# Taking the sum of the first mixture's results into the projection, block by block

## The chip, the cores and the metric

The kernel runs on one core of one Trainium2 chip. It is one program of some 88,600 executed instructions on five engines: TensorE (PE, matmuls; PEld is its weight load), VectorE (DVE), ScalarE (ACT), GpSimd (POOL) and SyncE (SP, which here issues most of the transfers). Every engine works through its own instructions in the order in which they were written, and engines meet through semaphores. The metric is the time on the device in microseconds; lower is better.

## The reference

The program is a small graph network on 6250 nodes of 256 features (100,000 edges): a graph convolution, a mixture of experts, a graph attention layer, a second mixture. The change lies between the first mixture and the attention. What is computed there, in short:

```python
# first mixture: each node goes to its 2 best of 6 experts, share-weighted
x = x + routing_weights[:, 0:1] * result_of_choice_0 + routing_weights[:, 1:2] * result_of_choice_1
# attention layer: normalise every node's 256 features, project them with a 256 x 256 matrix,
# and form 4 + 4 logits of each node out of the projection
n = (x - mean(x)) / sqrt(var(x) + 1e-5)
h = n @ W                                  # 256 -> 4 heads x 64
a_src, a_dst = sum(h * att_src), sum(h * att_dst)
```

Here the logits are taken as eight more columns of the weights, so that one product of width 264 gives both (`w_raw[:, :, D:WIDTH]`).

## The kernel before

The nodes stay in SBUF all the time as `a.nodes`, 49 tiles of 128 nodes by 256 features, handled as 7 blocks (`NB`) of 7 tiles (`BT`). The program is a row of stages; a stage (`Stage`) frees its semaphores at its end and lets all engines meet at a barrier. There is no scheduler: what an engine does, and in which order, is what its function in the stage says.

The experts leave the two results of each node in a DRAM table, `results`. Then come the two stages of this case.

**The sum (`add_results`, line 1671).** SP brings the results block by block (two transfers of 896 KB a block, the first and the second choice) into a ring of three buffers, `got`. VectorE adds them: per tile and choice one instruction (L1705) that multiplies the result with the node's share and adds it to the node, 98 in all. The second mixture ends with the same function.

**The projection (`project`, line 1718).** VectorE first takes statistics of all 49 tiles (L1810), aggregates them (L1813), and prepares the inverse variance (L1815, L1816); ScalarE takes one square root over all (L1777). Then VectorE and ScalarE prepare the weights: the eight columns (L1820, L1824), and a split of the weights into a high and a low part (L1779, L1827). Then a loop over the 7 blocks runs on every engine. Within a block the tiles go in pairs, `PAIRS = [(0, 1), (2, 3), (4, 5), (6,)]`, with two buffers of each kind. For pair j:

- VectorE normalises the tiles (`norm`, L1837),
- TensorE transposes them into PSUM (`turn_pair`, L1864),
- ScalarE rounds them to the high part (`f_hi`, L1799), VectorE subtracts it for the low part (`f_lo`, L1846),
- TensorE multiplies: three products (high-high, high-low, low-high), 12 matmuls for two tiles (L1879),
- ScalarE copies the 260 and 4 columns out (`copy_h`, L1788 and L1789),
- when a block is copied, SP stores it (L1762, L1764).

VectorE's order in a block is norm(0), norm(1), then f_lo(0), norm(2), f_lo(1), norm(3), f_lo(2), f_lo(3). ScalarE copies the products of pair j-1 after it has rounded pair j.

Of the kernel before, what the change touches and what calls it, by code (L numbers as in the profile page):

```python
# [12 lines left out]
P = 128  # L13
N = 6250
E = 100000
D = 256
# [31 lines left out]
class Arena:  # L48


    def __init__(self, nc, stack):
# [3 lines left out]
        self.degree = sb("degree", [P, NT])  # L55
        self.ident = sb("ident", [P, P], F32)
# [924 lines left out]
class Routed:  # L981


    def __init__(self, nc, stack, name, moe):
        sb = lambda n, shape, dtype=F32: stack.enter_context(nc.sbuf_tensor(f"{name}_{n}", shape, dtype))
        ng, ne, nl = groups_of(moe) + 4, moe.experts, moe.hidden + 1
        self.w_hi = sb("w_hi", [P, ne, nl, KD, D], mybir.dt.float32r)
        self.w_lo = sb("w_lo", [P, ne, nl, KD, D], mybir.dt.float32r)
        self.share = sb("share_all", [P, NT, 2])
        self.group_expert = sb("group_expert", [P, ng])  # L990
        self.group_expert_id = sb("group_expert_id", [P, ng], I32)
        self.group_row_id = sb("group_row_id", [P, ng], I32)
        self.bias_raw = sb("bias_raw", [P, moe.hidden, D])
        self.out_bias = sb("out_bias", [P, ne, D])


def route(nc, a, r, name, moe):
# [12 lines left out]
    with Stage(nc, f"{name}_route") as st:  # L1010
# [191 lines left out]
        def _(dve):  # L1202
# [38 lines left out]
            def pick(b):  # L1241
# [24 lines left out]
                share = r.share[:, b * BT:(b + 1) * BT, :]  # L1266
# [404 lines left out]
def add_results(nc, a, r, name, out=None):  # L1671

    with Stage(nc, f"{name}_sum") as st:
# [6 lines left out]
        @block.sync  # L1680
        def _(sp):
            for b in range(NB):
                if b >= 3:
                    sp.wait_ge(both_added, (b - 2) * BT)
                for c in range(2):
                    sp.dma_start(got[:, b % 3, c, :, :], results[c][:, b * BT:(b + 1) * BT, :]  # L1686
                                 ).then_inc(got_in[b % 3], 16)
            if out is not None:
                rows = out.rearrange("(t p) d -> p t d", p=P)
                for b in range(NB):  # L1690
                    sp.wait_ge(both_added, (b + 1) * BT)
                    sp.dma_start(rows[:, b * BT:(b + 1) * BT, :], a.nodes[:, b * BT:(b + 1) * BT, :]
                                 ).then_inc(stored, 16)
                sp.wait_ge(stored, 16 * NB)

        @block.vector
        def _(dve):
            for b in range(NB):
                dve.wait_ge(got_in[b % 3], 32 * (b // 3 + 1))
                for c, ready in ((0, first_added), (1, both_added)):  # L1700
                    for t in range(b * BT, (b + 1) * BT):
                        if c:
# [3 lines left out]
                                                 scalar=r.share[:, t, c:c + 1], in1=x, op0=ALU.mult, op1=ALU.add  # L1706
# [3 lines left out]
def mix(nc, a, name, moe, w, out=None):  # L1710
    with ExitStack() as stack:
# [3 lines left out]
        add_results(nc, a, r, name, out)  # L1715


def project(nc, a, w):


# [5 lines left out]
    with Stage(nc, "proj") as st:  # L1726
# [4 lines left out]
        terms = st.sbuf("terms", [P, KD, 2, D])  # L1731
        stats = st.sbuf("stats", [P, NT, 6])
# [11 lines left out]
        spare_cleared, stored = st.sem("spare_cleared"), st.sem("stored")  # L1744
        block = st.stack.enter_context(nc.Block())
        node = lambda t: a.nodes[:, ds(t, 1), :].rearrange("p o d -> p (o d)")

        def blocks(eng, body):
            with eng.Fori(0, NB) as b:
                body(b)  # L1750

        @block.sync
        def _(sp):
            sp.dma_start(w_raw[:, :, 0:D], w["L1_gnn_W"].rearrange("(k p) n -> p k n", p=P)).then_inc(weights_in, 16)
            for i, name in enumerate(("L1_gnn_att_src", "L1_gnn_att_dst")):
                sp.dma_start(att[:, i, :], w[name].to_broadcast([P, D])).then_inc(weights_in, 16)
            rows = a.projected_dram.ap().rearrange("(t p) d -> p t d", p=P)
            logits = a.logit_dram.ap().rearrange("(t p) d -> p t d", p=P)
# [7 lines left out]
            blocks(sp, store)  # L1766
# [8 lines left out]
        def _(act):  # L1775
            act.wait_ge(var, 1)
            act.activation(moments[:, :, 3], moments[:, :, 2], ACT.Sqrt).then_inc(scale, 1)  # L1777
            act.wait_ge(w_complete, 1)
            act.activation(w_hi[:, :, :], w_raw[:, :, :], ACT.Copy).then_inc(w_hi_ready, 1)  # L1779
            act.wait_ge(spare_cleared, 2)  # L1780

            def tiles(b):
# [10 lines left out]
                for j, ts in enumerate(PAIRS):  # L1793
# [6 lines left out]
                    if j:  # L1800
                        copy_h(j - 1)
                copy_h(NPAIR - 1)

            blocks(act, tiles)

        @block.vector
        def _(dve):
            o = Order(dve, own)
            for t in range(NT):
                o.mark(dve.bn_stats(stats[:, t, :], a.nodes[:, t, :]))  # L1810
            o.wait_apart(settled)
            for t in range(NT):
                o.mark(dve.bn_aggr(moments[:, t, 0:2], stats[:, t, :]))  # L1813
            o.wait()
            o.link(dve.tensor_scalar(moments[:, :, 2], moments[:, :, 1], EPS, None, ALU.add))  # L1815
            dve.reciprocal(moments[:, :, 2], moments[:, :, 2]).then_inc(var, 1)  # L1816
# [11 lines left out]
            dve.wait_ge(scale, 1)  # L1828

            def tiles(b):  # L1830
                def norm(j):
# [3 lines left out]
                    for k, t in enumerate(PAIRS[j]):  # L1835
                        at = ds(b * BT + t, 1)
                        last = dve.tensor_scalar(normed[:, j % 2, k, :], node(b * BT + t), moments[:, at, 0:1].rearrange("p o d -> p (o d)"),  # L1837
                                                 moments[:, at, 3:4].rearrange("p o d -> p (o d)"), ALU.subtract, ALU.mult)
                    last.then_inc(normed_ready, 1)

                norm(0)
                norm(1)
                for j, ts in enumerate(PAIRS):
# [4 lines left out]
                    if j + 2 < NPAIR:  # L1848
                        norm(j + 2)

            blocks(dve, tiles)

        @block.tensor
        def _(pe):
# [28 lines left out]
            blocks(pe, tiles)  # L1883
# [536 lines left out]
def program(nc, aps):  # L2420
    with ExitStack() as stack:
# [6 lines left out]
        mix(nc, a, "mix0", first_mixture(aps), aps)  # L2428
# [6 lines left out]
        mix(nc, a, "mix1", second_mixture(aps), aps, out=aps["out"])  # L2435
# [46 lines left out]
```

## Time and profile before

| what | us |
|---|---|
| median of three runs | 4346.43 (4345.36 to 4347.86) |
| the profiled execution, its own time | 4344.95 |
| its span, first to last instruction | 4343.1 |
| the sum and the projection, first transfer to the first one of the next stage (2070.53 to 2211.38) | 140.85 |

In the views, times are us from the start of the span. A row of the timeline has a start, a length, the engine, the line of the kernel, the operation and what it writes and reads; "x4" says that four instructions are merged, and the brackets at its end give the idle time of the engine just before and what ended it. A row of windows has the stretch and its length, then the busy time (and count) of PE, PEld, DVE, ACT and POOL, and at last the clock that TensorE was granted (1.00 is 2.4 GHz, 0.50 is 1.2 GHz), the share of the transfer engines that was busy, and GB/s.

### The profile page before, as it was taken

To read this page: it belongs to the slowest core of one execution; us is meant where nothing else is said; L and a number is where in the kernel's file an instruction comes from. 1 tells how busy PE (TensorE), PEld (TensorE's weight loads), DVE (VectorE), ACT (ScalarE), POOL (GpSimd) and SP (SyncE) were. 2 spreads that over 40 slices of the span, in tenths; PEclk is the share of its full clock that TensorE was granted. 3 is DMA by queue.
4 is the path that set the end of the run, shared out by engine and by line. 5 is a ranking of instruction groups with operands and counts; after the bars stand their busy time and mean duration, and the time that the engine had idled before them with its cause. 6 is when DMAs were issued, how large, how long until landed. Compare 5 with 4: busy or idle time off the path is not lost. (4 is left out here: it accounts for less than half of the span.)

```text
span 4343.1 us, 88599 instructions
## 1 busy us (share of the span) xinstructions
PE 3132.5 (72%) x16197; PEld 2451.0 (56%) x16198; DVE 2720.6 (63%) x7982; ACT 1477.9 (34%) x3632; POOL 2517.0 (58%) x2504
## 2 busy tenths in 40 slices
PE   2666776765999954899267740999999999834782
PEld 1444443443777743898266640767676777634782
DVE  5333333333788876455779982677777777786555
ACT  1333333333555532565122210222222222212561
POOL 3777777775445436233047765777777777526341
PEclk6777778777999965899699985899999999955996
DMA  5333333333000023232420001333333333223346
GB/s 185 104 105 105 105 105 105 104 105 121 8 13 14 14 64 131 86 97 80 141 53 3 3 3 31 97 98 97 97 97 97 97 97 98 78 61 127 112 125 213
DMA packets 260085, 377.75 MB, mean 87 GB/s; under 512 B 94738, under 2 KB 194343, under 8 KB 259756
## 3 DMA queue, kind: packets, MB, share of 16 engines
q0 software_dynamic: 105312, 262.64, 21.2%
q1 hardware_dynamic: 154700, 114.32, 9.4%
q8 instruction: 24, 0.39, 0.0%
q14 instruction: 49, 0.40, 0.0%
HBM read 295.16 MB, written 81.08 MB: 87 GB/s over the span
## 5 line engine op out<-in xcount | busy, mean ns | idle before, releaser
L458 POOL DMA_INDIRECT att_rows<-projected,att_picked x782 | 781.6, 999 | 316.9 <-issue 223.0
L563 PE MATMUL agg_part<-agg_rows,agg_hot 128*128 x1760 | 682.1, 528 | 320.7 <-ACT agg_rows L513 144.5
L458 POOL DMA_INDIRECT agg_rows<-normed,agg_picked x782 | 745.2, 953 | 283.0 <-issue 216.8
L563 PEld LDWEIGHTS agg_part<-agg_rows,agg_hot 128*128 128x128 f32 x1760 | 402.7, 253 | 599.8 <-issue 548.6
L513 ACT ACTIVATE agg_rows<-agg_rows,agg_group_weight 128x256 f32<-128x256 f32 x782 | 354.9, 501 | 667.8 <-DMA agg_rows<-normed,agg_picked 667.8
L535 DVE TENSOR_TENSOR sums<-sums,agg_part 128x257 f32 x440 | 186.6, 424 | 630.9 <-PE agg_part L563 629.4
L2366 PE MATMUL att_part<-att_weighted,att_hot 128*128 128x260 f32 x1760 | 494.6, 404 | 0.2 <-DVE att_weighted L2314 0.2
L1496 POOL DMA_INDIRECT results<-mix_experts_result,mix_experts_result_id x220 | 213.8, 972 | 373.3 <-DVE mix_experts_result L1588 339.4
L2314 DVE TENSOR_TENSOR att_weighted<-att_rows,att_weighted 128x512 f32<-128x512 f32 x440 | 306.1, 696 | 175.0 <-issue 175.0
L2349 PEld LDWEIGHTS att_ps_logit<-att_table,att_hot_turned 128*128 128x128 f32 x1760 | 241.9, 192 | 269.0 <-issue 267.8
L2370 PE MATMUL att_ps_warm<-att_warm,att_ident 128*128 128x512 f32 x880 | 365.1, 496 | 0.0
L2349 PE MATMUL att_ps_logit<-att_table,att_hot_turned 128*128 x1760 | 276.3, 262 | 82.2 <-DVE att_z L2306 51.0
L1995 POOL DMA_INDIRECT maxima_got<-source_logit,maxima_picked x266 | 277.5, 1043 | 88.2 <-issue 76.8
L2366 PEld LDWEIGHTS att_part<-att_weighted,att_hot 128*128 128x128 f32 x1760 | 301.3, 191 | 27.7 <-DVE att_weighted L2314 1.4
L1143 POOL DMA_INDIRECT slots<-mix_route_row_out,mix_route_slot_id x196 | 195.2, 996 | 144.2 <-DVE mix_route_slot_id L1300 88.1
L2261 ACT ACTIVATE att_hot_turned<-att_ps_hot 128x256 fp32r<-128x256 f32 x440 | 168.6, 383 | 320.8 <-PE att_ps_hot L2358 317.9
L2035 PE MATMUL maxima_ps_rows<-maxima_table,maxima_row_hot_turned 128*128 128x196 f32 x1032 | 206.8, 344 | 98.3 <-ACT maxima_row_hot_turned L2018 98.3
L2268 ACT ACTIVATE att_source<-att_rows 128x8 f32 x440 | 91.8, 209 | 454.9 <-issue 364.8
L2358 PE MATMUL att_ps_hot<-att_ident,att_hot 128*128 128x128 f32 x880 | 162.3, 268 | 102.3 <-DVE att_hot L2286 102.3
L771 POOL TENSOR_TENSOR conv_layer_work<-conv_layer_work,conv_shift 128x1024 f32<-128x1024 f32 x49 | 125.9, 2569 | 188.4 <-ACT conv_layer_work L734 188.4
L2035 PEld LDWEIGHTS maxima_ps_rows<-maxima_table,maxima_row_hot_turned 128*128 128x128 f32 x1032 | 167.9, 191 | 116.3 <-ACT maxima_row_hot_turned L2018 61.2
L2328 DVE TENSOR_TENSOR attention_sums<-attention_sums,att_part 128x260 f32 x440 | 187.2, 425 | 31.5 <-PE att_part L2366 1.5
(364 smaller groups left out, 6817.4 us busy)
## 6 DMA issues: line engine op xcount, KB each, us to landing
mix_experts_rows<-slots SPq DMA_DIRECT2D x110, 258.0 KB
mix_sum_got<-results SPq DMA_DIRECT2D x28, 896.0 KB
agg_rows<-normed,agg_picked POOLq DMA_INDIRECT x782
att_rows<-projected,att_picked POOLq DMA_INDIRECT x782
projected<-attention_sums SPq DMA_DIRECT2D x7, 910.0 KB
nodes<-x SPq DMA_DIRECT2D x7, 896.0 KB, 12.5
normed<-nodes SPq DMA_DIRECT2D x7, 896.0 KB, 5.5
conv_x_in<-x SPq DMA_DIRECT2D x49, 128.0 KB
```

Of the source, the lines that this page charges most:

```text
L458: pool.indirect_dma_start(rows[:, half * U + u, g, 0:width], None, source, bass.IndirectOffsetOnAxis(picks.picked[:, at, u * GE + g:u * GE ...
L513: last = act.activation(x, x, ACT.Copy, scale=tables.weight[:, ds(g, 1), i])
L563: last_mm = pe.matmul(part[u % 2][:, :], hot[:, u % HOT, g, :], rows[:, ds(place, 1), g, :].rearrange("p o d -> p (o d)"), start=(g == 0), ...
L1143: pool.indirect_dma_start(slots, bass.IndirectOffsetOnAxis(slot_id[:, par, i:i + 1].bitcast(U32), 0), row_out[:, par, i // 2, :], None).th ...
L1496: pool.indirect_dma_start(results, bass.IndirectOffsetOnAxis(result_id[:, u, k:k + 1].bitcast(U32), 0), result[:, u % 2, k, :], None).then ...
L1995: pool.indirect_dma_start(got[:, half, c, :], None, a.logit_dram.ap(), bass.IndirectOffsetOnAxis(picked[:, half, c:c + 1].bitcast(U32), 0) ...
L2035: mm = pe.matmul(out, row_hot_turned[:, 1 - par, q, :], table[:, :, :].rearrange("p h a -> p (h a)"), start=True, stop=True)
L2314: dve.tensor_tensor(out, x, p[:, :, :, None].to_broadcast([P, GE, H, C]), ALU.mult).then_inc(rows_weighted, 1)
L2328: dve.tensor_tensor(total, total, part[u % 2][:, :], ALU.add).then_inc(added, 1)
L2349: mm = pe.matmul(ps_logit[u % 2][:, g, :], hot_turned[:, u % 2, g, :], table[:, ds(j, 1), k, :].rearrange("p o d -> p (o d)"), start=k == ...
L2366: mm = pe.matmul(part[u % 2][:, :], hot[:, u, g, :].bitcast(F32), weighted[:, u % WRING, g, :], start=(g == 0), stop=(g == GE - 1))
L2370: pe.matmul(ps_warm[:, :], ident[:, :], warm[:, :], start=True, stop=True)
```

## The change

The sum of the first mixture loses its stage. `project` now brings the results itself and adds them block by block: VectorE's `add(b, j)` adds both choices of the tiles of one pair and takes their statistics, and `measure(b)` aggregates the statistics of a block. Block 0 is added and measured ahead of the loop; the adds of block b+1 stand within block b, two pairs behind f_lo(0) and norm(2), two behind f_lo(1) and norm(3), and `measure(b+1)` behind f_lo(2). The square root is taken per block (`root`), on ScalarE within block b after the copies of pair 2. The weights are now prepared ahead of block 0's adds. SP issues the loads of block 0, then the weights, then the loads of blocks 1 and 2; later ones one block's store ahead. The loop over blocks is written out on every engine, so that all addresses are constants. The shares move to a buffer that outlives the mixture (`a.share`). The second mixture's sum keeps its stage.

```diff
-def mix(nc, a, name, moe, w, out=None):
+def mix(nc, a, name, moe):
...
-        add_results(nc, a, r, name, out)
...
+        got = st.sbuf("got", [P, 3, 2, BT, D])
...
+            def load(b):
+                if b >= 3:
+                    sp.wait_ge(both_added, (b - 2) * BT)
+                for c in range(2):
+                    sp.dma_start(got[:, b % 3, c, :, :], results[c][:, b * BT:(b + 1) * BT, :]
+                                 ).then_inc(got_in[b % 3], 16)
+
+            load(0)
             sp.dma_start(w_raw[:, :, 0:D], w["L1_gnn_W"].rearrange("(k p) n -> p k n", p=P)).then_inc(weights_in, 16)
             for i, name in enumerate(("L1_gnn_att_src", "L1_gnn_att_dst")):
                 sp.dma_start(att[:, i, :], w[name].to_broadcast([P, D])).then_inc(weights_in, 16)
...
+            load(1)
+            load(2)
...
-            blocks(sp, store)
+            for b in range(NB):
+                if b + 3 < NB:
+                    load(b + 3)
+                store(b)
...
-            act.wait_ge(var, 1)
-            act.activation(moments[:, :, 3], moments[:, :, 2], ACT.Sqrt).then_inc(scale, 1)
+            def root(b):
+                act.wait_ge(var, b + 1)
+                act.activation(moments[:, b * BT:(b + 1) * BT, 3], moments[:, b * BT:(b + 1) * BT, 2], ACT.Sqrt
+                               ).then_inc(scale, 1)
+
             act.wait_ge(w_complete, 1)
             act.activation(w_hi[:, :, :], w_raw[:, :, :], ACT.Copy).then_inc(w_hi_ready, 1)
+            root(0)
...
                     if j:
                         copy_h(j - 1)
+                if b + 1 < NB:
+                    root(b + 1)
                 copy_h(NPAIR - 1)
...
+            def add(b, j):
+                if j == 0:
+                    dve.wait_ge(got_in[b % 3], 32 * (b // 3 + 1))
+                for c, ready in ((0, first_added), (1, both_added)):
+                    for k in PAIRS[j]:
+                        t = b * BT + k
+                        if c:
+                            dve.wait_ge(first_added, t + 1)
+                        x = a.nodes[:, t, :]
+                        dve.scalar_tensor_tensor(out=x, in0=got[:, b % 3, c, k, :], scalar=a.share[:, t, c:c + 1],
+                                                 in1=x, op0=ALU.mult, op1=ALU.add).then_inc(ready, 1)
+                dve.wait_ge(both_added, b * BT + PAIRS[j][-1] + 1)
+                for k in PAIRS[j]:
+                    o.mark(dve.bn_stats(stats[:, b * BT + k, :], a.nodes[:, b * BT + k, :]))
+
+            def measure(b):
+                o.wait_apart(settled)
+                for t in range(b * BT, (b + 1) * BT):
+                    o.mark(dve.bn_aggr(moments[:, t, 0:2], stats[:, t, :]))
+                o.wait()
+                inverse = moments[:, b * BT:(b + 1) * BT, 2]
+                o.link(dve.tensor_scalar(inverse, moments[:, b * BT:(b + 1) * BT, 1], EPS, None, ALU.add))
+                dve.reciprocal(inverse, inverse).then_inc(var, 1)
...
-            dve.wait_ge(scale, 1)
+            for j in range(NPAIR):
+                add(0, j)
+            measure(0)
...
+                dve.wait_ge(scale, b + 1)
                 norm(0)
                 norm(1)
...
                     if j + 2 < NPAIR:
                         norm(j + 2)
...
+                    if b + 1 < NB:
+                        if j < 2:
+                            add(b + 1, 2 * j)
+                            add(b + 1, 2 * j + 1)
+                        if j == 2:
+                            measure(b + 1)
```

Three places show what now stands in the engines' rows. On VectorE, in the projection's loop, from the low part of pair 1 to the block's end (before):

```order
L1846 TENSOR_TENSOR proj_f_lo<-proj_turn,proj_f_hi 128x512
L1837 ISA x2
L1837 TENSOR_SCALAR proj_normed<-nodes,proj_moments 128x256
L1845 REGISTER_ALU
L1846 TENSOR_TENSOR proj_f_lo<-proj_turn,proj_f_hi 128x512
L1845 REGISTER_ALU
L1846 TENSOR_TENSOR proj_f_lo<-proj_turn,proj_f_hi 128x256
L1749 REGISTER_ALU
L1749 COMPARE_AND_BRANCH
```

The same stretch in the change, up to the first norms of the next block:

```order
L1880 TENSOR_TENSOR proj_f_lo<-proj_turn,proj_f_hi 128x512
L1870 TENSOR_SCALAR proj_normed<-nodes,proj_moments 128x256
L1834 SCALAR_TENSOR_TENSOR nodes<-proj_got,share,nodes 128x256 x4
L1838 BN_STATS proj_stats<-nodes 128x6 x2
L1834 SCALAR_TENSOR_TENSOR nodes<-proj_got,share,nodes 128x256 x2
L1838 BN_STATS proj_stats<-nodes 128x6
L1880 TENSOR_TENSOR proj_f_lo<-proj_turn,proj_f_hi 128x512
L1843 BN_AGGR proj_moments<-proj_stats 128x2 x7
L1846 TENSOR_SCALAR proj_moments<-proj_moments 128x7
L1847 RECIPROCAL proj_moments<-proj_moments 128x7
L1880 TENSOR_TENSOR proj_f_lo<-proj_turn,proj_f_hi 128x256
L1870 TENSOR_SCALAR proj_normed<-nodes,proj_moments 128x256 x4
```

The adds and statistics of the next block's pairs 2 and 3 now stand between norm(3) and the low part of pair 2; those of pairs 0 and 1 stand likewise ahead of the low part of pair 1. On ScalarE, the end of a block in the loop (before); `ps_h00` and `ps_h01` hold the products of pair 2, `ps_h10` that of pair 3:

```order
L1789 ACTIVATE attention<-proj_ps_h00 128x4
L1788 ISA
L1788 ACTIVATE attention_sums<-proj_ps_h01 128x260
L1789 ISA
L1789 ACTIVATE attention<-proj_ps_h01 128x4
L1788 ISA
L1788 ACTIVATE attention_sums<-proj_ps_h10 128x260
L1789 ISA
L1789 ACTIVATE attention<-proj_ps_h10 128x4
L1749 REGISTER_ALU
L1749 COMPARE_AND_BRANCH
```

The same place in the change, from the rounding of pair 3 (`proj_moments` is the square root):

```order
L1811 ACTIVATE proj_f_hi<-proj_turn1 128x256
L1800 ACTIVATE attention_sums<-proj_ps_h00 128x260
L1801 ACTIVATE attention<-proj_ps_h00 128x4
L1800 ACTIVATE attention_sums<-proj_ps_h01 128x260
L1801 ACTIVATE attention<-proj_ps_h01 128x4
L1786 ACTIVATE proj_moments<-proj_moments 128x7
L1800 ACTIVATE attention_sums<-proj_ps_h10 128x260
L1801 ACTIVATE attention<-proj_ps_h10 128x4
```

The square root of the next block stands behind the four copies of pair 2 and ahead of the two of pair 3. On SP, at the head of the two stages (before):

```order
L1686 DMA mix_sum_got<-results 128x7x256 x14
L102 UNCONDITIONAL_BRANCH
L1752 UNCONDITIONAL_BRANCH
L1754 DMA proj_w_raw<-L_gnn_W 128x2x256
L1756 DMA proj_att<-L_gnn_att_src 128x256
L1756 DMA proj_att<-L_gnn_att_dst 128x256
```

And in the change:

```order
L1755 DMA proj_got<-results 128x7x256 x2
L1759 DMA proj_w_raw<-L_gnn_W 128x2x256
L1761 DMA proj_att<-L_gnn_att_src 128x256
L1761 DMA proj_att<-L_gnn_att_dst 128x256
L1755 DMA proj_got<-results 128x7x256 x6
L1767 DMA projected<-attention_sums 128x7x260
L1769 DMA source_logit<-attention_sums 128x7x4
```

Two of the fourteen loads stand ahead of the weights, six between them and the first store, and the other six one pair ahead of each of the next three stores.

## Rows read from the trace of the kernel before

**Rows 1.** The page's first line.
```profile
span 4343.1 us, 88599 instructions
```

**Rows 2.** Windows: length; busy PE, PEld, DVE, ACT, POOL; granted clock, DMA share, GB/s.
```profile
2070.50:2118.40 47.90, 0.00 (x0) 0.00 (x0) 38.88 (x98) 0.03 (x1) 0.03 (x1) 0.50 0.85 269
2142.40:2152.80 10.40, 9.00 (x51) 8.38 (x51) 4.80 (x12) 3.56 (x12) 0.00 (x0) 0.67 0.01 2
2161.10:2203.50 42.40, 37.85 (x287) 34.14 (x287) 23.77 (x55) 23.88 (x92) 0.00 (x0) 1.00 0.38 112
```

**Rows 3.** Timeline (start, length, engine, line) of the sum, then the projection's head.
```profile
2070.53 31.17 SPq L1686 DMA_DIRECT2D mix_sum_got<-results  x14
2078.45 38.88 DVE L1705 SCALAR_TENSOR_TENSOR nodes<-mix_sum_got,mix_share_all,nodes 128x256 f32<-128x256 f32 x98 [22.32 <-DMA mix_sum_got<-results]
2118.40 16.10 DVE L1810 BATCH_NORM_STATS2 proj_stats<-nodes 128x6 f32<-128x256 f32 x49 [1.07 <-PEq L105]
2138.64 1.22 DVE L1820 TENSOR_TENSOR proj_terms<-proj_w_raw,proj_att 128x512 f32<-128x512 f32 x2
2142.45 1.38 DVE L1837 TENSOR_SCALAR proj_normed<-nodes,proj_moments 128x256 f32 x4
```

**Rows 4.** Costliest groups by line: busy, mean ns, idle before.
```profile
L1705 DVE SCALAR_TENSOR_TENSOR nodes<-mix_sum_got,mix_share_all,nodes 128x256 f32<-128x256 f32 x196 | 77.8, 475 | 45.7 <-DMA mix_sum_got<-results 45.7
```

**Rows 5.** Busy time by stretch: loads of results; the weights' transfers.
```profile
2077.00:2078.00 1.00, 0.00 (x0) 0.00 (x0) 0.00 (x0) 0.00 (x0) 0.00 (x0) 0.50 1.09 348
2119.00:2124.00 5.00, 0.00 (x0) 0.00 (x0) 5.00 (x17) 0.65 (x1) 0.05 (x1) 0.50 0.58 105
```

**Rows 6.** Timeline of the projection's first block, continued.
```profile
2145.02 0.69 DVE L1846 TENSOR_TENSOR proj_f_lo<-proj_turn,proj_f_hi 128x512 fp32r<-128x512 f32 x1 [1.19 <-ACT proj_f_hi L1799]
2148.93 0.39 ACT L1788 ACTIVATE attention_sums<-proj_ps_h 128x260 f32 x1 [3.08 <-PE proj_ps_h L1879]
2149.58 0.63 ACT L1799 ACTIVATE proj_f_hi<-proj_turn 128x512 fp32r<-128x512 f32 x1
2152.82 1.38 DVE L1837 TENSOR_SCALAR proj_normed<-nodes,proj_moments 128x256 f32 x4 [0.17 <-issue]
```

**Rows 7.** Timeline of the projection's third block.
```profile
2161.11 1.38 DVE L1837 TENSOR_SCALAR proj_normed<-nodes,proj_moments 128x256 f32 x4
2163.28 0.69 DVE L1846 TENSOR_TENSOR proj_f_lo<-proj_turn,proj_f_hi 128x512 fp32r<-128x512 f32 x1 [0.78 <-ACT proj_f_hi L1799]
2163.89 0.73 DVE L1837 TENSOR_SCALAR proj_normed<-nodes,proj_moments 128x256 f32 x2
2167.22 0.69 DVE L1846 TENSOR_TENSOR proj_f_lo<-proj_turn,proj_f_hi 128x512 fp32r<-128x512 f32 x1 [1.69 <-ACT proj_f_hi L1799]
2169.83 0.39 ACT L1788 ACTIVATE attention_sums<-proj_ps_h 128x260 f32 x1 [0.96 <-PE proj_ps_h L1879]
```

**Rows 8.** Timeline of its last block and the next stage's first transfer.
```profile
2194.49 1.38 DVE L1837 TENSOR_SCALAR proj_normed<-nodes,proj_moments 128x256 f32 x4
2204.22 0.17 ACT L1789 ACTIVATE attention<-proj_ps_h 128x4 f32 x1
2211.38 0.36 SPq L1956 DMA_DIRECT2D maxima_src<-src_of_edge  x1
```

**Rows 9.** Routing of the first mixture: timeline of VectorE around one block's statistics.
```profile
1639.28 2.38 DVE L1208 BATCH_NORM_STATS2 mix_route_stats<-nodes 128x6 f32<-128x256 f32 x7
1642.69 0.20 DVE L1214 RECIPROCAL mix_route_moments<-mix_route_moments 128x7 f32<-128x7 f32 x1
1646.74 0.17 DVE L1222 COPY mix_route_row_out<-mix_route_node_id 128x7 f32<-128x7 f32 x1 [3.85 <-ACT mix_route_moments L1153]
```

**Rows 10.** The tile of the routing's moments: its square roots; who waited (us, times).
```profile
L1153 ACT ACTIVATE mix_route_moments<-mix_route_moments x14: 206/216/217, 1572.7 to 3958.3; 128x7 f32<-128x7 f32 x14
  DVE mix_route_row_out L1222: 15.7, 13
```

**Rows 11.** Busy time over the routing's middle.
```profile
1600.00:1700.00 100.00, 55.72 (x230) 46.64 (x229) 75.22 (x357) 38.48 (x68) 68.14 (x71) 0.58 0.36 125
```

More of the change, by code:

```diff
@@ L55, in __init__ @@
         self.degree = sb("degree", [P, NT])
+        self.share = sb("share", [P, NT, 2])
         self.ident = sb("ident", [P, P], F32)
@@ L1687, in _ @@
                                  ).then_inc(got_in[b % 3], 16)
[L1688 to L1694, printed above, removed]
+            rows = out.rearrange("(t p) d -> p t d", p=P)
+            for b in range(NB):
+                sp.wait_ge(both_added, (b + 1) * BT)
+                sp.dma_start(rows[:, b * BT:(b + 1) * BT, :], a.nodes[:, b * BT:(b + 1) * BT, :]
+                             ).then_inc(stored, 16)
+            sp.wait_ge(stored, 16 * NB)
         @block.vector
@@ L1744, in project @@
         spare_cleared, stored = st.sem("spare_cleared"), st.sem("stored")
+        got_in = [st.sem(f"got_in{i}") for i in range(3)]
+        first_added, both_added = st.sem("first_added"), st.sem("both_added")
         block = st.stack.enter_context(nc.Block())
[L1746 to L1750, printed above, removed]
         @block.sync
         def _(sp):
+            rows = a.projected_dram.ap().rearrange("(t p) d -> p t d", p=P)
+            logits = a.logit_dram.ap().rearrange("(t p) d -> p t d", p=P)
+            results = a.results_dram.ap()[0:2 * NP, :].rearrange("(c t p) d -> c p t d", c=2, p=P)
+            def load(b):
[5 more added lines that the diff above has]
+            load(0)
             sp.dma_start(w_raw[:, :, 0:D], w["L1_gnn_W"].rearrange("(k p) n -> p k n", p=P)).then_inc(weights_in, 16)
@@ L1801, in tiles @@
                         copy_h(j - 1)
+                if b + 1 < NB:
+                    root(b + 1)
                 copy_h(NPAIR - 1)
-            blocks(act, tiles)
+            for b in range(NB):
+                tiles(b)
         @block.vector
@@ L1849, in tiles @@
                         norm(j + 2)
-            blocks(dve, tiles)
+                    if b + 1 < NB:
[4 more added lines that the diff above has]
+                            measure(b + 1)
+            for b in range(NB):
+                tiles(b)
         @block.tensor
@@ L1881, in tiles @@
                     mm.then_inc(h_ready, 1)
-            blocks(pe, tiles)
+            for b in range(NB):
+                tiles(b)
 def find_maxima(nc, a, src_of_edge, dst_of_edge):
```

31 lines of the change are left out of this document (11 added, 20 removed).

## The prediction

> **What bounds the kernel now.** The page gives the span, 4343.1 us [rows 1]; its chain of waits covers only the last stage here, so I read the two stages by stretches and then along the timeline. By stretches [rows 2]: for the 47.9 us of the sum TensorE and ScalarE do nothing, and VectorE works 38.88 us. In the projection's steady blocks it is the other way round: TensorE is busy 37.85 of 42.4 us at the full clock, VectorE 23.77. What the reader should see: VectorE has some 44% of these blocks free, and the sum is VectorE's work alone. So the question is whether the sum fits into the free time, and what waits for it there.
>
> The timeline [rows 3]: the first load is issued at 2070.53, VectorE starts to add at 2078.45 when block 0's two loads have landed, 98 adds follow without a wait, the statistics start at 2118.40, the weights' chain at 2138.64, the first norm at 2142.45. The last copy of the last block ends at 2204.22 + 0.17 = 2204.39, and the next stage's first transfer goes out at 2211.38, 6.99 us later, after the last stores [rows 8]. That tail is the same in both kernels, so I work out when the last copy ends.
>
> **Up to the first norm.** The weights now stand behind block 0's two loads and ahead of the other loads. Their transfers kept the transfer engines busy for 58% of 5 us, 2.9 us [rows 5]. Behind the loads, which landed at 2078.45, that gives 2078.45 + 2.9 = 2081.35. Bounds: 2078.45 if they pass beside the loads; the upper one is a rival below. I take the first, by the order of issue. The weights' chain takes 2142.45 - 2138.64 = 3.81 us [rows 3], so add(0) starts at 2085.16.
>
> An add takes 38.88/98 = 0.397 us from start to start, a tile's statistics 16.10/49 = 0.329 [rows 3]. A block has 14 and 7: 5.56 + 2.30. Before, VectorE ran all first adds of a block ahead of the second ones; in pairs it must wait for itself: the statistics of each pair for its last add, four times, and for the lone tile the second add for the first, once. An add lasts 0.475 us [rows 4], 0.08 more than its pitch, and I estimate 0.04 for the hand-over: 0.12, five times, 0.60 (bounds 0.08 and 0.20 each). Sum 8.46. Then the aggregation: in the routing stage, which does just this per block of seven, it is 1.23 us from the end of the statistics (1639.28 + 2.38 = 1641.66) to the end of the reciprocal (1642.69 + 0.20) [rows 9], and the last statistics end 0.08 after their pitch. The square root takes 0.22 [rows 10] and I add 0.1 for its two hand-overs. The first norm starts at 2085.16 + 8.46 + 0.08 + 1.23 + 0.32 = 2095.25, 47.2 us earlier than before. ScalarE's table load for the square root lies under block 0's adds and costs nothing.
>
> **A block with adds.** Two versions, since TensorE's clock decides two of the steps: at the lower clock, as in the first block before [rows 3, 6], and at the full one, as in the third [rows 7]. Along VectorE's queue, from norm(0):
>
> - to f_lo(0), through transpose and rounding: 2145.02 - 2142.45 = 2.57 (lower), 2163.28 - 2161.11 = 2.17 (full).
> - f_lo(0) and norm(2): 0.61 (2163.89 - 2163.28) and two norms at 0.33 each: 1.27.
> - all adds and statistics of the next block: 8.46, with f_lo(1) (0.61) and norm(3) (0.33) among them.
> - f_lo(2) to the first copy of its product: 2148.93 - 2145.02 = 3.91 (lower), 2169.83 - 2167.22 = 2.61 (full).
> - the four copies of pair 2: 2149.58 - 2148.93 = 0.65. Only behind them stands `root`, 0.22 + 0.1; and VectorE's next norm(0) waits for it.
>
> Sum: 18.12 us at the lower clock, 16.42 at the full one. measure(b+1) and f_lo(3) lie beside the matmuls of pair 2. Before, a block took (2194.49 - 2152.82)/5 = 8.33 [rows 6, 8]. So the wait that ends last changes: VectorE's queue, and at its end a wait for the square root that is queued on ScalarE behind copies that wait for TensorE. Behind VectorE's waiting norm(0) stands everything that it does, and TensorE waits for that. The routing stage shows this wait: VectorE stood 3.85 us for the root, whose ScalarE was held by other work [rows 9], and 15.7 us in 13 waits in total [rows 10].
>
> Which clock? Before, the steady blocks had 1.00, with TensorE busy 89% [rows 2]. In the change it does the same work in twice the time, broken by VectorE's adds: 4.74 us (two pairs, 8 adds, 4 statistics, two self-waits) ahead of f_lo(1), 3.72 ahead of f_lo(2). The nearest stretch is the routing stage, in which VectorE leads and TensorE is busy 56%: granted clock 0.58 [rows 11], which is a mixture of 0.50 and 1.00 with 16% at the upper level. I take that: 18.12 - 0.16 x 1.70 = 17.85 a block, six times: 107.1 us.
>
> A page says this more strongly: the Trainium skill, "TensorE: Matmul & The Clock Gate", section "HAM oscillation — how this bites in real kernels", tells of a kernel in which every burst of matmuls behind a wait starts at the lower clock again. By that rule no block would see the upper clock, and the sum would be 1.6 us longer (six times 0.27), within my range; the routing's 0.58 says not quite.
>
> **The last block** has no adds: 2204.39 - 2194.49 = 9.90 us [rows 8], and what the first block took more than the others while the clock rose, (2152.82 - 2142.45) - 8.33 = 2.04: 11.94.
>
> **Costs of nothing.** The loads of block b+3 are issued at least two blocks, some 36 us, ahead of their adds; one landed in 7.9 us (2078.45 - 2070.53). Without that cover each would stand in VectorE's queue. Each stands ahead of a store on SP, but what it waits for, block b's adds, is over before block b starts. The written-out loop saves the turn, 0.17 us of VectorE a block [rows 6], which the sum above already leaves out. The second mixture's sum only reads another buffer.
>
> **The sum.** 2095.25 + 107.1 + 11.94 = 2214.3, against 2204.39: 9.9 us later. On the profiled execution's own 4344.95 that is 4354.9; the median of the runs is 1.5 us above that execution, so 4356 for the median. The sum gains 47 us at the start and loses 57 in the blocks. A difference of 0.2% (8.7 us) is about what a measurement of this kernel tells from no change; the forecast lies at 0.22%.
>
> **Rivals.**
> 1. *TensorE keeps its full clock* (the other side: not slower). Six blocks of 16.42 = 98.5, the first block's 2.04 and the last's 9.90: the last copy at 2095.25 + 110.4 = 2205.7, 1.3 us later, 4347.7. For it: the work per block is the same, and the clock was 1.00 in the steady blocks before. Against it: the waits between pairs, and 0.58 in the routing. It decides from about a quarter of the time at the full clock on: then the loss is under 8.7 us. 20%.
> 2. *VectorE never waits and its own work sets the block.* A block's VectorE work of before, 23.77 x 8.33/42.4 = 4.67 us [rows 2], + 8.46 + 1.23 = 14.36; six of them 86.2, so 2095.25 + 86.2 + 11.94 = 2193.4, 11 us earlier: 4335.4, faster. For it: ScalarE has half its time free (23.88 of 42.4). Against it: `root` stands behind pair 2's copies in ScalarE's rows, and f_lo(0) has nothing ahead of it to fill the way through TensorE. 8%.
> 3. *The weights land behind all six first loads.* Four more loads of 917 KB at 348 GB/s [rows 5] are 10.5 us: 4366.8. For it: all go through one queue at its full rate; against it: they are issued ahead of these four. 6%.
>
> **How the numbers follow.** The forecast has 66%; its own range is 4350 to 4360: the weights 2.9 us earlier, hand-overs of 0.08 or 0.20 (35 of them, -1.4 to +2.8), no full clock (+1.6), a last block without the 2.04. Rival 1 has 20%, rival 2 8%, rival 3 6%. The range 4346 to 4361 takes in the forecast and rival 1, and leaves out the other two. Slower by over 0.2% (above 4355.1): some two thirds of the forecast and rival 3, 0.49; within: the rest of the forecast and most of rival 1, 0.41; faster: rival 2 and a remainder, 0.10.
>
> **What would show it.** First add at about 2085 and first norm at about 2095; norm(0) to norm(0) near 18 us in six blocks; ahead of each norm(0) a VectorE wait for ScalarE's `proj_moments` of 1.5 to 3 us; TensorE waiting for `proj_f_lo` two to four us at pairs 1 and 2; a granted clock of 0.5 to 0.7 over the blocks; no VectorE wait for `proj_got` after block 0. Wrong would be: a clock near 1.00, a block under 15 us, or a first norm past 2100.

## The result and the profile after

The changed kernel is faster: 4333.35 us (4328.19 to 4341.65) against 4345.2 (4334.97 to 4351.71), a ratio of 0.9972 with a 95% interval of 0.9965 to 0.9979. The prediction was 4356 us, slower. The profiled execution took 4335.79 us.

The page's first line, which answers to [rows 1]:

```profile
span 4334.0 us, 88226 instructions
```

The timeline of the changed stage (start, length, engine, line): the first load, the first add, the first norm, the next blocks' norms, the last copy, the next stage's first transfer. These answer to [rows 3, 8].

```profile
2071.40 1.27 SPq L1755 DMA_DIRECT2D proj_got<-results  x2
2086.25 1.67 DVE L1834 SCALAR_TENSOR_TENSOR nodes<-proj_got,share,nodes 128x256 f32<-128x256 f32 x4
2096.24 1.06 DVE L1870 TENSOR_SCALAR proj_normed<-nodes,proj_moments 128x256 f32<-128x256 f32 x3 [0.28 <-ACT proj_moments L1786]
2112.98 1.38 DVE L1870 TENSOR_SCALAR proj_normed<-nodes,proj_moments 128x256 f32<-128x256 f32 x4 [1.51 <-ACT proj_moments L1786]
2130.42 1.38 DVE L1870 TENSOR_SCALAR proj_normed<-nodes,proj_moments 128x256 f32<-128x256 f32 x4 [2.80 <-ACT proj_moments L1786]
2198.94 1.39 DVE L1870 TENSOR_SCALAR proj_normed<-nodes,proj_moments 128x256 f32<-128x256 f32 x4 [2.81 <-ACT proj_moments L1786]
2208.41 0.17 ACT L1801 ACTIVATE attention<-proj_ps_h 128x4 f32<-128x4 f32 x1
2215.65 0.35 SPq L1998 DMA_DIRECT2D maxima_src<-src_of_edge  x1
```

Sum and projection took 2211.38 - 2070.53 = 140.85 us before [rows 3, 8] and take 2215.65 - 2071.40 = 144.25 now: **3.4 us more**. The change loses time where it was made, as forecast, if less. The gain must lie elsewhere. It lies in the attention walk (`attend`), some 500 us later, whose code the change doesn't touch: from its first gather to its last product it took 1090 us (2701.9 to 3791.9) and now takes 1077 (2705.9 to 3782.9). What lies ahead of the two stages, between them and the walk, and behind the walk differs by less than 1 us each. Over the same 200 us of it, the windows (length; busy PE, PEld, DVE, ACT, POOL; clock, DMA share, GB/s) of before:

```profile
2900.00:3100.00 200.00, 185.32 (x987) 140.44 (x987) 146.20 (x492) 57.86 (x246) 145.69 (x147) 1.00 0.37 98
```

and of after:

```profile
2900.00:3100.00 200.00, 183.76 (x999) 142.51 (x999) 145.58 (x501) 58.77 (x250) 148.82 (x149) 1.00 0.37 99
```

Clock, durations and transfer rate are alike; every engine just does 1 to 2% more instructions. The walk is a loop whose round has eight steps, written out, and one branch back at its end (the turn). TensorE's `att_part` behind two successive turns of that loop, before:

```profile
3219.50 0.62 PE L2349 MATMUL att_ps_logit<-att_table,att_hot_turned 128*128 x4 [0.75 <-DVE att_z L2306]
3220.18 1.11 PE L2366 MATMUL att_part<-att_weighted,att_hot 128*128 128x260 f32 x4
...
3239.68 1.11 PE L2366 MATMUL att_part<-att_weighted,att_hot 128*128 128x260 f32 x4
```

and after:

```profile
3218.19 0.62 PE L2391 MATMUL att_ps_logit<-att_table,att_hot_turned 128*128 x4 [0.61 <-DVE att_z L2348]
3218.87 1.11 PE L2408 MATMUL att_part<-att_weighted,att_hot 128*128 128x260 f32 x4
...
3238.11 1.11 PE L2408 MATMUL att_part<-att_weighted,att_hot 128*128 128x260 f32 x4
```

19.50 us a round before, 19.24 after; as a mean over the walk's middle 19.51 and 19.25. Over 55 rounds that is 14 us, about what the walk lost.

### The profile page after: what moved, and what is told of

Its sections match the earlier page's. It is cut to its first block and busy times, and to the rows that moved or that the text cites. A ratio compares the mean times of both kernels' runs of the same rounds, so it can differ in the third digit from the quotient of the medians.

```text
span 4334.0 us, 88226 instructions
## 1 busy us (share of the span) xinstructions
PE 3135.3 (72%) x16197; PEld 2468.7 (57%) x16198; DVE 2710.3 (63%) x7994; ACT 1480.0 (34%) x3638; POOL 2520.0 (58%) x2504
```

## Experiments

What can shorten a walk that wasn't edited? Theory A: the data's places; the shares' tile now lies ahead of all later tiles. Theory B: the code's places; the written-out projection puts more instructions ahead of the walk. Theory C: scatter. In the table, "stages" is sum and projection as above, "attend" the walk from first gather to last product, "round" the mean round, all from each run's own profile. Ratios are to the kernel before, run beside it, with their 95% interval; a time stands for runs with one execution.

| run | ratio or us | stages | attend | round |
|---|---|---|---|---|
| before | 1 | 140.85 | 1090.0 | 19.51 |
| the change | 0.9972 (0.9965 to 0.9979) | 144.25 | 1077.0 | 19.25 |
| e1_share_place | 1.0002 (0.9992 to 1.0011) | 141.1 | 1089.9 | 19.53 |
| e2_written_out | 0.9959 (0.9945 to 0.9973) | 139.5 | 1073.3 | 19.31 |
| e3_both_no_sum | 0.9962 (0.9949 to 0.9976) | 139.5 | 1074.9 | 19.31 |
| e4_root_early | 0.9959 (0.9945 to 0.9972) | 142.5 | 1070.0 | 19.26 |
| e5_tensor_out | 0.9999 (0.999 to 1.0008) | 140.5 | 1091.9 | 19.53 |
| e6_vector_out | 0.9979 (0.9968 to 0.9989) | 141.3 | 1083.8 | 19.37 |
| e7_scalar_out | 0.9988 (0.9979 to 0.9997) | 140.0 | 1087.4 | 19.46 |
| e8_spread | 0.9931 (0.9918 to 0.9945) | 126.5 | 1067.5 | 19.25 |
| e9_shift45 | 0.9976 (0.9966 to 0.9986) | 141.3 | 1084.4 | 19.40 |
| e10_shift1 | 4346.43 us | 141.3 | 1089.6 | 19.51 |
| e11_shift16 | 4335.21 us | 140.6 | 1084.5 | 19.38 |
| e16_shift64 | 4335.00 us | 141.5 | 1076.7 | 19.32 |
| e12_shift128 | 4346.49 us | 140.7 | 1091.4 | 19.53 |
| e14_scalar_shift87 | 4339.18 us | 141.3 | 1081.6 | 19.46 |
| e13_after_back | 0.9993 (0.9984 to 1.0002) | 144.8 | 1079.9 | 19.44 |
| e15_spread_back | 0.9947 (0.9934 to 0.9961) | 126.4 | 1079.8 | 19.45 |
| e17_after_same_place | 0.999 (0.9981 to 0.9999) | 144.7 | 1083.1 | 19.46 |
| e18_before_moved | 0.9969 (0.9957 to 0.9982) | 141.1 | 1081.4 | 19.34 |

The round is the steadier of the two walk columns. Attend also holds the walk's first steps, of which none to eight take 3.7 us instead of 2.4 in a single profile (six before, seven after, eight in e5, one in e13, none in e8): up to 10 us that have nothing to do with the round. The stages are steady too: where neither of the two was edited (before, e1, e9 to e12, e14, e16, e18) they take 140.6 to 141.5 us, and with the change's own code (after, e13, e17) 144.3 to 144.8.

**Data or code.** The shares' tile alone, moved beside the degrees:

```
+        self.share = sb("share", [P, NT, 2])
...
-        self.share = sb("share_all", [P, NT, 2])
...
```

> The kernel before with one edit: the shares' tile is allocated beside the degrees, as in the change, so that every tile allocated later lies 392 bytes further on; no instruction is added or removed. Theory A, that the 13 us which the attention walk loses (1090 to 1077 us between the two profiles) come with the data's places: attend falls to about 1077 us here and the kernel to about 4332 us. Theory B, that they come with the place of the walk's code in the instruction streams: attend stays at 1090 us, a round of eight steps at 19.5 us, and the kernel at 4345 us. Theory C, that the walk's time scatters from run to run: it comes out anywhere between.

The loop alone, written out on its four engines:

```
-            with eng.Fori(0, NB) as b:
+            for b in range(NB):
                 body(b)
```

> The kernel before with one edit: the projection's loop over the seven blocks is written out on SyncE, ScalarE, VectorE and TensorE; the sum stays a stage of its own and the shares' tile stays where it was. Theory A (data's places): attend stays at 1090 us and the kernel at 4345 us. Theory B (the code's place): attend falls to about 1077 us, a round of eight steps from 19.5 to 19.25 us, and the kernel to about 4332 us, or less by what the loop's turns cost the projection (nothing by the prediction's sum, which priced the turns at zero; the two stages together took 140.85 us before).

Both, the sum still a stage of its own:

> Both edits of the two other kernels, without the sum in the projection: what is left between this kernel and the changed one is the fusion alone. Sum and projection as two stages should take 140.85 us as before. If the fusion costs what the changed kernel's profile shows beside the one before (about 3.4 us longer from the first load to the next stage's first instruction), this kernel is some 3 us faster than the changed one, near 4330 us, under theory A as under theory B; under theory C it stays at 4345 us.

Theory A falls: the data's place does nothing. So does C: e1, e5, e10 and e12, each a kernel of its own, come out at 19.51 to 19.53 us a round like before. The written-out loop alone brings 0.41%, more than the whole change. And e3 against the changed kernel, at nearly the same round, is the fusion by itself: 139.5 us for the stages against 144.25, so it costs some 4.7 us against stages whose loop is written out too (3.4 against before); the ratios, 0.9962 and 0.9972, differ in the same sense, though their intervals overlap.

**Which engine.** The same edit on one engine at a time:

```
-            blocks(pe, tiles)       # e5; dve in e6, act in e7
+            for b in range(NB):
+                tiles(b)
```

> The kernel before with the projection's loop written out on TensorE alone; the other engines keep it. If the place of TensorE's own code sets the length of the attention walk's round, attend falls from 1090 to about 1075 us and a round of eight steps from 19.51 to about 19.3 us, the kernel to about 4330 us. If another engine's code does it, attend stays at 1090 us and the kernel at 4343 us.

> The kernel before with the projection's loop written out on VectorE alone. If VectorE's code place sets the walk's round (at the round's turn TensorE waits 0.75 us for VectorE's att_z before, 0.61 us in the changed kernel), attend falls to about 1075 us and the kernel to about 4330 us; if not, 1090 us and 4343 us. The projection's blocks stay at 8.35 us if the turn's 0.22 us is another engine's, else 8.13 us.

> The kernel before with the projection's loop written out on ScalarE alone. If ScalarE's code place sets the walk's round, attend falls to about 1075 us and the kernel to about 4330 us; if not, 1090 us and 4343 us.

TensorE's code does nothing. VectorE's shortens the round by 0.14 us, ScalarE's by 0.05; e2 has both and 0.20. (A block of the projection, from one first f_lo to the next, took 8.35 us before, 8.34 in e5 and e6, 8.18 in e7, 8.13 in e2: the loop's turn that counted there was ScalarE's.)

**Place or written-out loop.** All loops stay; tiny copies to a spare tile move VectorE's walk on.

```
+            for n in range(45):     # 1, 16, 64, 128 in the others
+                dve.tensor_copy(spare[:, n:n + 1], a.columns[:, 0:1])
             dve.tensor_copy(ident[:, :], a.ident[:, :]).then_inc(table_ready, 1)
```

> The kernel before, its loops kept, with 45 tiny copies to a spare tile (columns of 128x1) on VectorE at the head of the attention walk. Writing VectorE's projection loop out had put 45 rows more ahead of the walk's loop (1724 rows before, 1769 after it), and the round of eight steps fell from 19.51 to 19.37 us. If the place of the code alone did it, this kernel's round is 19.37 us too, attend is some 8 us shorter than 1090 us and the kernel near 4340 us. If it was something else in the written-out loop (registers, the loop's own state), the round stays at 19.51 us and the kernel is at 4345 us or up to 3 us later for the copies.

> As the kernel with 45 copies, with one. If the round depends on where the loop lies within a small group of rows (45 is one more than a multiple of four), the round is 19.37 us; if on a larger scale, or not on the place, 19.51 us.

> As the kernel with 45 copies, with 16. In a dependence on small groups of up to sixteen rows it leaves the round at 19.51 us; in a dependence on a larger scale it may fall to 19.37 us; if the place does nothing, 19.51 us.

> As the kernel with 45 copies, with 128. In a dependence on small groups, 19.51 us; on a scale of hundreds of rows it may come out at either, 19.37 or 19.51 us, or longer; if the place does nothing, 19.51 us.

> The kernel before, loops kept, with 64 tiny copies on VectorE at the head of the walk. If the pattern repeats at 64 rows, the round is 19.51 us and VectorE's longer gap lies at the round's end as before; if only at 128, the gap lies some 64 rows earlier, in the round's fourth or fifth step, and the round may be near 19.38 us.

It is the place: 45 idle copies make the kernel 0.24% faster, while 1 and 128, with one execution each, leave it and its round where they were. The small-group theory, by which 1 should have acted like 45 and 16 have done nothing, falls, and so does a repeat at 64. What moves can be seen on VectorE. Most pairs of `att_z` and the next `att_hot` start 0.07 us after one another; in the kernel before, one pair a round, at its end, has 0.15 (the second row begins when the first has ended):

```profile
3235.69 0.15 DVE L2306 TENSOR_TENSOR att_z<-att_z,att_ps_logit 128x8 f32<-128x8 f32 x1
3235.84 0.43 DVE L2286 TENSOR_TENSOR att_hot<-columns,att_step_dst 128x256 fp32r<-128x256 f32 x1
```

With 128 copies it is at the same pair again:

```profile
3237.61 0.15 DVE L2307 TENSOR_TENSOR att_z<-att_z,att_ps_logit 128x8 f32<-128x8 f32 x1
3237.76 0.43 DVE L2287 TENSOR_TENSOR att_hot<-columns,att_step_dst 128x256 fp32r<-128x256 f32 x1
```

With one copy that pair has 0.07, and the extra time stands two instructions earlier, ahead of `att_weighted`, 0.66 us behind its predecessor's start (others 0.55, a round's first 0.63):

```profile
3237.05 0.16 DVE L2301 SCALAR_TENSOR_TENSOR att_z<-att_z 128x8 f32<-128x8 f32 x1
3237.71 0.69 DVE L2315 TENSOR_TENSOR att_weighted<-att_rows,att_weighted 128x512 f32<-128x512 f32 x1 [0.50 <-issue]
```

With 45 the same 0.66 stands in the sixth step of the round, with 64 0.68 in the fifth, and with 16 in the first step as 0.11 ahead of `attention_sums`. In the changed kernel it is in the fifth, with the idle time put down to issue, as in the others:

```profile
3226.13 0.16 DVE L2342 SCALAR_TENSOR_TENSOR att_z<-att_z 128x8 f32<-128x8 f32 x1
3226.81 0.69 DVE L2356 TENSOR_TENSOR att_weighted<-att_rows,att_weighted 128x512 f32<-128x512 f32 x1 [0.51 <-issue]
```

So a gap of about 0.1 us sits at a fixed place in the instruction stream, and moving the code moves it through the loop. The traces allow a count. With its register and semaphore rows, which the views leave out, VectorE has 160 rows in a round. Counted from the turn, a gap of 0.12 us stands ahead of rows 31 and 159 before, 128 rows apart. With n copies it comes n rows earlier, to within two rows: at 158 with 1, 114 with 45, 95 with 64, and with 128 at 31 and 159 again. So a round holds one or two of these gaps; the runs with one take 19.25 to 19.40 us a round, those with two 19.38 to 19.53. ScalarE has one too. From the start of `att_hot_turned` to that of `att_source` it takes 1.40 to 1.42 us in most steps, but 1.47 in the seventh step of the round before:

```profile
3232.19 0.38 ACT L2261 ACTIVATE att_hot_turned<-att_ps_hot 128x256 fp32r<-128x256 f32 x1 [0.57 <-PE att_ps_hot L2358]
3233.66 0.21 ACT L2268 ACTIVATE att_source<-att_rows 128x8 f32 x1 [1.09 <-issue]
```

With ScalarE alone moved, loops kept (the same edit on ScalarE, 87 copies):

> The kernel before, loops kept, with 87 tiny copies on ScalarE at the head of the walk, as many rows as its written-out projection adds (593 to 680). If ScalarE's place matters by itself, the walk's round is 19.46 us as with the written-out loop, and ScalarE's longer step from copy to source (1.48 us in the round's seventh step, others 1.40 to 1.42) moves to the first step; if not, 19.51 us and it stays in the seventh.

The round fell to 19.46 us, as in e7, and the seventh step has 1.42. The long step isn't to be seen in the first one. ScalarE's gap, 0.07 us, stands ahead of row 105 of its round before, and of row 5 in e7: the written-out loop moves it by 100 rows and not by 87. With 87 it should stand at row 18, where ScalarE waits for TensorE anyway, and it can't be seen there.

**The changed kernel put back.** The stage of the maxima lies between the projection and the walk.

```
+            for n in range(73):     # VectorE; 80 in e17
+                dve.tensor_copy(spare[:, 0, n:n + 1], a.columns[:, 0:1])
...
+            for n in range(35):     # ScalarE; 165 in e17, in the stage of the maxima
+                act.activation(spare[:, 1, n:n + 1], a.columns[:, 0:1], ACT.Copy)
```

> The changed kernel with 73 tiny copies on VectorE and 35 on ScalarE at the head of the attention walk, so that the walk's loop lies 128 rows behind its place of before on both engines (1724 to 1852, 593 to 721). In the kernel before, 128 rows on VectorE gave the round of 19.53 us again. If the place is all that shortened the walk, the round comes back to 19.5 us, attend to 1090 us, and the kernel to the time of before plus what the two stages lost (3.4 us by the profiles): some 4349 us, and some us more for the 73 copies if they aren't hidden. If something else of the change shortened the walk, the round stays at 19.25 us and the kernel at 4333 us.

> The changed kernel with 80 tiny copies on VectorE at the walk's head and 165 on ScalarE at the end of the maxima stage, where it is idle: its walk then lies 128 and 256 instructions further than before. If those offsets are equivalent to none, the round of eight steps is 19.51 us as before, and the kernel shows the fusion alone: before plus the 3.4 us that sum and projection lost, some 4348 us; at most 2 us less for the scatter of the walk's first steps. If the place isn't what shortened the walk, the round is 19.25 us and the kernel at 4333 us.

> The kernel before, its sum and its loops kept, with 48 tiny copies on VectorE at the walk's head and 91 on ScalarE at the end of the maxima stage: the walk then lies exactly as far on as in the changed kernel. If the place is all, the round is 19.25 us, attend some 13 us shorter, and the kernel near 4331 us, below the changed one by what the fusion costs; if the change's own work shortens the walk, 19.51 us and 4345 us.

The counts in e9 and e13 left out register moves and bare waits; e17 and e18 rest on a count of all instructions, by which the changed walk lies 48 further on VectorE and 91 on ScalarE. The direction is as expected: the changed kernel put back goes from 0.9972 to 0.9993 and 0.999, no longer faster by more than 0.2%, and the kernel before, moved on, gains 0.31% with its sum and loops untouched. But neither reached its round: e17 has 19.46 and not 19.51, e18 19.34 and not 19.25. Their gaps show why. In the changed kernel they stand at row 100 on VectorE and row 3 on ScalarE, 59 and 102 rows earlier than before (or a multiple of 128 more), so the counts of 48 and 91 are 11 short on both engines. With 59 and 102, e17's gaps should stand at rows 20 and 148 of VectorE and 94 of ScalarE, and they do. So e17 lies 11 rows beyond the place that it was to have, e18 11 short of it (its gaps are at 111 and 14), and no run has the changed kernel at the old place. Where the 11 rows come from stays open. So the sign of the fusion alone rests on the stages' 3.4 and 4.7 us, not on these two ratios.

**Can the fusion pay?** In the changed kernel VectorE waits for the square root, and TensorE for VectorE; waits over its blocks (us in total, times, longest):

```profile
PE proj_ps_h L1920 <- DVE proj_f_lo L1880: 32.9, 19, 3.8
DVE proj_normed L1870 <- ACT proj_moments L1786: 14.5, 7, 2.8
```

First, the root ahead of the third pair's copies:

```
+                    if j == NPAIR - 1 and b + 1 < NB:
+                        root(b + 1)
                     if j:
                         copy_h(j - 1)
-                if b + 1 < NB:
-                    root(b + 1)
                 copy_h(NPAIR - 1)
```

> The changed kernel with one edit: ScalarE takes the root of the next block's moments right after the last f_hi of a block, ahead of the copies of its third pair, and not behind them. In the changed kernel VectorE waits 14.5 us in seven waits for that root, 2.80 us in most blocks. If VectorE's stream alone sets the block, each of six blocks loses up to 2.8 us, 15 us in all. If TensorE's matmuls of the last two pairs, which run up to 2130.4 us while the norm begins at 2130.42 us, hold the next block's transposes back, a block loses only the 0.8 us that TensorE now waits for that norm, 5 us in all. Attend as in the changed kernel, 1077 us, by theory B, since the number of instructions on each engine is the same, and by theory A.

The stages get 1.7 us shorter, less than either theory had and nearer to the second. VectorE's wait for the root goes and turns up one step on, at the first f_lo of a block; over e4's blocks:

```profile
DVE proj_f_lo L1880 <- ACT proj_f_hi L1811: 19.9, 8, 3.3
DVE proj_normed L1870 <- ACT proj_moments L1786: 0.3, 1, 0.3
```

So that wait must be filled, with the next block's first pair; then one pair after each f_lo, and not two after each of the first two:

```
                 norm(0)
                 norm(1)
+                if b + 1 < NB:
+                    add(b + 1, 0)
...
-                        if j < 2:
-                            add(b + 1, 2 * j)
-                            add(b + 1, 2 * j + 1)
+                        if j + 1 < NPAIR:
+                            add(b + 1, j + 1)
```

> The changed kernel with the early root and with the next block's additions dealt out one pair to each gap of VectorE: the first pair's between the two first norms and the first f_lo, the next after each f_lo, and not two pairs behind each of the first two. If VectorE's stream sets the block once its waits for f_hi are filled (19.9 us in eight waits in the kernel with the early root alone), the six blocks fall from 16.9 us (changed kernel) to 14.9 us, the two stages from 144.3 to about 132 us, and the kernel to about 4314 us. If TensorE at the lower clock sets it instead, blocks stay near 17 us and the kernel at 4325 us as with the early root alone.

> The kernel with the additions spread over the gaps and the early root, its walk put back by the same 73 and 35 copies. Sum and projection take 126.5 us in it against 140.9 us before; if that gain is its own and the walk returns to 1090 us, the kernel is 14 us faster than before, some 4331 us; if the place was all, it is at 4345 us.

Stages 126.5 us: 14.4 less than before, 17.8 less than in the change. From one block's first f_lo to the next it takes 14.05 us in e8, with VectorE busy 81.97 of 84.30 us:

```profile
2093.90:2178.20 84.30, 57.41 (x330) 50.33 (x330) 81.97 (x247) 28.78 (x109) 0.00 (x0) 0.82 0.50 142
```

e8 is the fastest of all, 0.69% under before; e15, with its walk at a worse place, keeps 0.53%. Of these some 30 and 23 us only the stages' 14.4 belong to the schedule; the rest lies, by the profiles, mostly in the walk, whose round is 19.45 us in e15 and so not back either.

## Why the prediction was wrong

**The step that failed is the sum.** It carried 9.9 us from two stages to the whole kernel and took the rest of the program, 4200 us of it, as unchanged; for the walk it gave no reason. The two stages lost 3.4 us, and the walk, which the sum put at nothing, gained 13. The prediction had asked what the written-out loop saves at its own turns, and not what more instructions ahead of it do to a loop further on. The runs show that in its place: e2, with only that edit, e9, with only the place.

**Up to the first norm: right.** The add at 14.85 us after the first load (forecast 14.63), the first norm at 24.84 (forecast 24.72). The weights landed as taken, by the order of issue, and rival 3's 10.5 us didn't come.

**The blocks: right in kind, too long.** Six of them took 2198.94 - 2096.24 = 102.7 us, not 107.1. Each shows what was forecast: VectorE waits 1.5 to 2.8 us for `proj_moments` ahead of each next norm(0), TensorE 1.2 to 3.8 us for `proj_f_lo` at pairs 1 and 2. The term that was mis-sized is the clock, taken from the routing as 0.58:

```profile
2096.20:2199.00 102.80, 64.97 (x336) 56.66 (x336) 82.05 (x247) 29.11 (x114) 0.00 (x0) 0.74 0.41 117
2199.00:2209.00 10.00, 7.59 (x56) 6.69 (x56) 4.71 (x11) 5.05 (x20) 0.00 (x0) 1.00 0.32 95
```

0.74 is 48% at the upper level; with that share the prediction's own two versions give 18.12 - 0.48 x 1.70 = 17.30 a block and 103.8 us, 1.1 from the measurement. What the Trainium skill tells of one kernel ("TensorE: Matmul & The Clock Gate", "HAM oscillation — how this bites in real kernels"), every burst behind a wait at the lower clock, doesn't carry over to these waits: taken as a rule, as the prediction weighed it, it is further off still, and the trace doesn't agree, as nearly half the time was at the upper level.

**The last block: 2.3 us too long.** It took 2208.58 - 2198.94 = 9.64 us. The 2.04 us added for a rising clock weren't paid; the granted clock there was 1.00, in the second row above.

Together the last copy came 137.18 us after the first load against 133.86 before, 3.3 us later and not 9.9; rival 1, the full clock, with 1.3 us, was nearer in size, but the blocks didn't have it.

**Costs of nothing: half right.** No add waited for its loads after block 0 (VectorE's idle time ahead of all 98 adds is 0.2 us). The turn was put to VectorE at 0.17 us a block; it was ScalarE's (e7: 8.35 to 8.18).

**Rival 2**, VectorE never waiting, had 14.36 us a block, and the reasons against it named the two waits. They held for the change; with both removed, e8 has 14.05. That this rival's 4335.4 us lies close to the measured 4333.35 is luck: the stages lost time as forecast, and the gain came from the walk.

## What to carry to other kernels

A change that writes a loop out, or adds instructions, moves all later code of that engine; compare every loop after it between the two traces before the difference is put down to the edit. When a difference is a few tenths of a per cent, a control that only moves the code (a few dozen idle copies) tells a schedule's gain from a place's. Where an engine takes in work from another stage, deal it out into the engine's own waits, and first move what those waits hang on: here that made the difference between 3.4 us lost and 14.4 us won.

## What the hardware showed that was not expected

The same loop, with the same instructions and data, took 19.25 to 19.53 us a round depending on how many instructions stood ahead of it on VectorE and ScalarE. VectorE's gaps of 0.12 us stand 128 rows apart within one round, and a shift by 128 brings them back to the same rows; shifts by 1, 16, 45 and 64 don't. The page's list of DMA queues (packets, MB, share) has transfers of instructions, before:

```profile
q8 instruction: 24, 0.39, 0.0%
q14 instruction: 49, 0.40, 0.0%
```

0.40 MB in 49 packets is 8.2 KB each, and 0.39 MB in 24 is 16 KB. Writing out TensorE's loop alone (e5) adds to the first queue only, VectorE's or ScalarE's alone (e6 and e7, with the same line) to the second only:

```profile
q8 instruction: 27, 0.44, 0.0%
q14 instruction: 50, 0.41, 0.0%
```

So the instructions of the two engines whose gaps are counted above come in 8.2 KB packets. Within the walk, from 2900 to 3700 us, there are none, only the walk's own two queues:

```profile
q0 software_dynamic: 27991, 77.66, 36.1%
q1 hardware_dynamic: 10512, 0.30, 0.7%
```

So in the steady walk the gap isn't a wait for such a transfer that the profile shows. The Trainium skill ("Runtime: NRT & Kernel Launch", "Instruction fetch mechanics") says that instructions come in blocks, 256 of them in 16 KiB, and that a taken branch out of the two blocks at hand forces a fetch. TensorE's packets agree with that size; for VectorE and ScalarE the measured 8.2 KB, half of it, decides. From that page's figures I estimate 128 instructions to 8.2 KB, the distance between two gaps; the fetch itself the trace doesn't show in the loop. That the gap stands at a packet's border is an argument from these numbers and not shown. Why 0.1 us on one engine costs the round up to 0.2 in one place and nothing in another is open too: in the faster rounds the steps alternate (2.26, 2.53, 2.27, 2.58 us after the turn) where in the slower ones they are even (2.37, 2.42, 2.31, 2.44).
